# Where VectorE waits for TensorE's far-sample matmuls in the deformable convolution of a four-layer kernel

## The diff under test

The wait for `far_used` is moved from behind the branch into the end of its If arm. Where the flag is not set, VectorE then waits only for `hat_used`, which the last near matmul raises, before it reads PSUM pair "0". TensorE's Else arm still raises `far_used` by 72, and the other places that wait for this semaphore are unchanged.

```diff
@@ -1656,10 +1656,10 @@
                         dve.wait_ge(sem(f"far_hy{u % SLOTS}"), 64 * at(m, len(FAR) // SLOTS, u // SLOTS + 1))
                         dve.wait_ge(sem("far_hx"), 64 * at(m, TAPS, u // NT + 1))
                         dve.tensor_tensor(hy[u % SLOTS], hy[u % SLOTS], hx[0][:, PAD:PAD + N], ALU.mult).then_inc(sem("far_ready"), 1)
+                    dve.wait_ge(sem("far_used"), at(m, len(FAR), len(FAR)))
                 with dve.Else():
                     dve.drain().then_inc(sem("far_ready"), len(FAR))
                 dve.wait_ge(sem("hat_used"), at(m, HALVES, HALVES))
-                dve.wait_ge(sem("far_used"), at(m, len(FAR), len(FAR)))
                 released(dve.scalar_tensor_tensor(xc, psum["0"], const("b0"), ximg, ALU.add, ALU.add), "0")
                 dve.drain().then_inc(sem("ximg_free"), 1)
```

## The computation

```python
off = conv(x, offset_w) + offset_b                  # 9 taps, (dy, dx) per output pixel
py, px = base_y + dy, base_x + dx
sampled = bilinear_gather(x, py, px)                # zero outside the image
out = einsum('bchwk,ock->bohw', sampled, weight) + bias
...
x = x + out                                         # input of the next layer's norm
```

## Baseline

| | |
|---|---|
| median of 3 runs | 2342.63 us (2340.99 to 2352.11) |
| span of the profiled execution | 2532.1 us |
| PE busy | 1926.7 us (76%) |
| VectorE (DVE) busy | 1494.0 us (59%) |
| ScalarE (ACT) busy | 1039.0 us (41%) |
| chain that ended last | PE 33%, issue 19%, DVE 18%, ACT 6%, DVE's queue 5% |

### Its profile

How to read it: one execution, slowest core, us unless ns; L and a number is a source line. 1 busy time by engine, 2 the same in 40 slices (tenths; PEclk the granted TensorE clock), 3 DMA queues, 4 the chain that set the end, 5 groups by cost and what they waited for, 6 DMA issues and landing times.

```text
span 2532.1 us, 35891 instructions
## 1 busy us (share of the span) xinstructions
PE 1926.7 (76%) x10992; PEld 1518.5 (60%) x10992; DVE 1494.0 (59%) x3449; ACT 1039.0 (41%) x1773; POOL 555.5 (22%) x535
## 2 busy tenths in 40 slices
PE   4777878887688777877778876786778877768749
PEld 1665656566556565756646665565656666556636
DVE  2356545876357754777447763577547864485363
ACT  3134144525363162733546253642627335443323
POOL 0000112021213323032222312133230422232020
PEclk7889989988899889988889888998889988888969
DMA  7901952474446734584455844476344844431410
GB/s 250 198 1 42 210 150 76 110 170 136 123 137 162 199 101 127 146 184 142 117 145 158 187 138 122 135 178 182 101 132 146 192 132 126 128 122 55 129 35 9
DMA packets 259912, 337.51 MB, mean 133 GB/s; under 512 B 29552, under 2 KB 191840, under 8 KB 259424
## 3 DMA queue, kind: packets, MB, share of 16 engines
q1 hardware_dynamic: 243648, 297.70, 44.7%
q0 software_dynamic: 14336, 29.39, 4.2%
q10 hardware_dynamic: 1696, 7.66, 0.8%
HBM read 267.56 MB, written 67.08 MB: 132 GB/s over the span
## 4 chain that ended last, share of the span: by engine, by line
PE 33%; issue 19%; DVE 18%; ACT 6%; DVEq 5%; DMA 5%; SPq 4%; another core or an unknown queue 4%; POOL 3%; ACTq 2%; PEld 0%; PEldq 0%; POOLq 0%
PE pair L948 5%; PE pair L1067 4%; POOL gotten L808 2%; PE pair L935 2%; PE pair L1235 2%; PE pair L1225 2%; PE pair L1115 2%; DMA dist<-hats 2%; PE pair L1127 2%; PE pair L1075 2%; DVE dist L1642 2%; PE pair L861 2%; PE pair L881 2%; DVE nmax L1751 1%
## 5 line engine op out<-in xcount | busy, mean ns | idle before, releaser
L948 PE MATMUL pair<-dist,thirds 128*128 128x256 f32 (+6 forms) x1440 | 299.2, 360 | 66.7 <-DVE dist L1642 60.7
L948 PEld LDWEIGHTS pair<-dist,thirds 128*128 128x128 f32 x1440 | 259.5, 205 | 115.3 <-DVE dist L1642 61.2
L1067 PE MATMUL pair<-vt,dist 128*128 128x128 f32 x2048 | 270.7, 288 | 37.3 <-DVEq L1745 32.9
L1067 PEld LDWEIGHTS pair<-vt,dist 128*128 128x128 f32 x2048 | 256.2, 202 | 60.5 <-DVEq L1745 49.8
L1433 ACT ACTIVATE hidden_sb<-pair,wring 128x128 f32<-128x128 f32 x644 | 184.3, 367 | 234.8 <-PE pair L1115 135.2
L808 POOL DMA_INDIRECT gotten<-ys,row x224 | 226.0, 1009 | 128.1 <-issue 65.8
L1115 PE MATMUL pair<-turned_sb,wring 128*128 128x128 f32 x1288 | 193.1, 295 | 65.1 <-DVEq L1796 37.2
L1127 PE MATMUL pair<-wring,hidden_sb 128*128 128x128 f32 x1288 | 184.5, 288 | 71.6 <-DVE tnF L1764 35.9
L1115 PEld LDWEIGHTS pair<-turned_sb,wring 128*128 128x128 f32 x1288 | 172.8, 205 | 106.6 <-DVEq L1796 61.9
L1642 DVE TENSOR_TENSOR dist<-dist,prob 128x1024 f32<-128x1024 f32 x144 | 173.9, 1224 | 95.7 <-DMA dist<-hats 46.9
L1127 PEld LDWEIGHTS pair<-wring,hidden_sb 128*128 128x128 f32 x1288 | 169.3, 202 | 81.7 <-issue 65.8
(11 more groups left out here) (256 smaller groups left out, 3162.0 us busy)
## 6 DMA issues: line engine op xcount, KB each, us to landing
dist<-hats SPq DMA_DIRECT2D x576, 128.0 KB
wring<-wa SPq DMA_DIRECT2D x161, 321.0 KB
wring<-wb SPq DMA_DIRECT2D x161, 321.0 KB
prob<-hats SPq DMA_DIRECT2D x288, 128.0 KB
hats<-dist SPq DMA_DIRECT2D x40, 512.0 KB, 3.9
ys<-by SPq DMA_DIRECT2D x70, 256.0 KB, 2.3
blocks_sb<-xs SPq DMA_DIRECT2D x28, 512.0 KB, 6.7
blocks_sb<-xs SPq DMA_DIRECT2D x14, 448.0 KB, 8.0
```

Source lines behind the costliest of these rows:

```text
L948: last = pe.matmul(pair[0][:, a:b], z[k // 3 % 2][:, c, k % 3, :], rhs(a, b), start=bank not in opened, stop=final, skip_group_check=True)
L1067: last = pe.matmul(psum[bank][:, 0:P], prT[j % 2][:, t, :], vt[:, t, :], start=(t == 0), stop=(t == NT - 1))
```

## Timing with the edit

The edit saved 0.64% of the run time.

The changed kernel takes 2328.93 us (median of 20 runs, 2323.89 to 2335.82) against 2343.12 us for the kernel before in the same comparison (20 runs, 2334.87 to 2353.73). The ratio is 0.9936, 95% interval 0.9922 to 0.9950: faster by 0.64%, 15.0 us (11.7 to 18.3 us).

A forecast was written before the change was run, and what follows sets the result against it. The bound was the serial hand-over from TensorE's near matmuls through VectorE's PSUM read and statistics to L854. Gains of 9.7 us over eight images, about two thirds (6.5 us) counted, took 2342.6 us to 2336 us, range 2327 to 2346 us.

The forecast's parts named there:

- The bounds that were to remain: At VectorE's read of PSUM (L1663): end of near matmuls or VectorE's own branch then bounds it; gains 9.7 us in all.
- TensorE's drain released all eight reads: At L1663: TensorE's Else-arm drain L1003 released it in all eight images, after 29.4 us of VectorE idle time in total.
- the forecast gains of 0: Third and seventh image at L1663: gain 0; in the third VectorE itself drains at most 0.2 us before the read.
- The rival of a shifted instruction stream: VectorE's branch passage becomes slow in most images, L1663 starts later: about 2347 us, 0.2% more; no chance of its own.
- The size: Whole kernel: about two thirds of the 9.7 us at the hand-over reaches the end, 6.5 us or 0.3%, giving 2336 us.
- the 0.5% that was given 0.76: Whole kernel: time within 0.5% of before, chance 0.76; faster by over 0.5% 0.19, slower by over 0.5% 0.05.
- the discount: Only two thirds of 9.7 us counted: profiled branch passages longer (span 8% above timed), some transfers and GpSimd not starting earlier.
- The forecast's own way to a clear gain: At the hand-over: earlier start passed on in full and quick passages dominate, 13 us, 2330 us; no chance of its own.

The follow-up runs named there:

- the second comparison: The changed kernel, unedited, timed once more against the kernel before: 2323.55 us, ratio 0.9914 (0.9882 to 0.9946).

## Looking back

### Why the prediction was right in its mechanism and short in its size

**What made the kernel faster.** VectorE's read of PSUM behind the convolution waited until TensorE had passed through its branch. In six of the eight images this put the read 1.8 us behind TensorE's last near matmul on average (0.15 to 2.9 us in three traces), at a place where TensorE itself has nothing to do until that read and the statistics behind it are done. In the other two, the third and the seventh, VectorE's own branch held it longer. With the wait only in the far arm, the read starts 0.04 us behind the matmuls in the six, and TensorE's idle time before its next matmul (L854) falls, summed over the images, from 40.6, 44.3 and 41.9 us (three traces of the kernel before, mean 42.3) to 32.1 and 31.8 us (two traces of the changed kernel), 10.3 us less. Three runs carry this cause: with the wait left in its old place but TensorE's branch left out, the kernel took 0.9956 of the time before (0.9933 to 0.9979); with the wait moved just behind the read, 0.9961 (0.9939 to 0.9983); and 22.2 us of delay added at this hand-over made the changed kernel 20.8 us slower (medians of two comparisons; 24 us by their ratios).

**The bounds that were to remain: right.** The forecast was that the end of the near matmuls or VectorE's own branch would bound the read, with gains by image of 1.7, 0.6, 0, 1.6, 2.2, 2.0, 0 and 1.6 us, 9.7 us in all. Measured as TensorE's idle time before L854, mean before less mean after: 0.6, 1.7, -0.1, 1.8, 2.1, 1.8, 0.0 and 2.4 us, 10.3 us in all. The third and the seventh image gain nothing, as forecast. The sum agrees better than its terms: the first image was forecast 1.1 us too high, the second 1.1 us too low, for the gap left by TensorE's branch varies from one execution to the next. The forecast also says that TensorE's drain released all eight reads. In the third and the seventh image it had ended 0.2 to 0.8 us ahead of VectorE's own; the forecast gains of 0 there rest on the right reading. With VectorE's branch left out as well, the read starts within 0.05 us of the matmuls in all eight.

**The rival of a shifted instruction stream: did not come.** In it the edit shifts VectorE's instructions so that its passage through its branch becomes slow in most images, at 2347 us. It was slow in the same two images before and after, and in every variant that kept VectorE's branch and added no instructions behind it. With four more instructions there in each image, it was late in the third and the eighth instead, so which images are slow can move when instructions are added.

**The size: this step failed.** Of the 9.7 us of hand-over the forecast let about two thirds, 6.5 us or 0.3%, reach the end, since branch passages were thought longer in the profiled execution and some transfers and GpSimd work would not start earlier. The measured 15 us are more than twice that, and 0.64% lies beyond the 0.5% that was given 0.76. The range of 2327 to 2346 us held the time by 2 us; the second comparison's 2323.55 us lies outside it. Two terms were mis-sized. First, the discount had no ground. TensorE's compare-and-branch takes 3.3 to 3.9 us in the first recording of before and 3.3 to 4.5 us in the three later ones, so its passages were not longer there. And the hand-over is passed on in full: the stretches from the last near matmul to the next sampling stage are 11.7 us shorter in sum (mean of three traces 1730.2 us, of two 1718.6 us), 10.3 us of it hand-over, and the added delay of 22.2 us cost 20.8 us. Taking all of the 9.7 us would have given 2333 us. The forecast's own way to a clear gain, 13 us and 2330 us, came nearest, and in part by luck: the full passing on came true, but the two slow passages of VectorE stayed slow, and what filled the sum up lies elsewhere.

Second, a term was missing. The spans of the traces differ by 16.5 us (mean 2343.1 against 2326.6): 11.7 us in those stretches, 4.2 us in the sampling stages (546.5 against 542.4 us) and 0.6 us elsewhere. Behind most of the 4.2 us stands TensorE's granted clock. When it is at 0.5 (1.2 GHz) over the first 7 us of a sampling stage, that stage takes 3.5 us more. Over the third to the eighth image this occurs in none, four and two stages of the three traces of the kernel before, on average two, and in one stage (the third image's) of each trace of the changed kernel. In these stages the clock is at 0.5 from 6.0 to 6.6 us ahead of the stage. Before it fell, TensorE had idled 1.9 to 2.1 us, in a stretch that began 9.3 to 9.8 us ahead of the stage; in the undisturbed stages of these traces that stretch is missing, or begins only 7.4 to 7.6 us ahead. It does not decide alone: with the added delay such a stretch began 9.0 us ahead of the third image's stage, the clock fell behind it, and was back at 1.0 before the stage began.

**What stays open.** That the change itself makes the low clock rarer is suggested by five traces, not shown: the variants with an early read have one such image, none, one and none (TensorE without its branch, the late wait, VectorE without its branch, the added delay), and the kernel before has had none as well. Why the idle stretch ahead of a stage falls where it does was not followed, and no run held it fixed. Shown are the 10 us of the hand-over, about two thirds of the measured gain.

**What TensorE's passage through its branch consists of.** TensorE's compare-and-branch into the Else arm takes 3.3 to 3.9 us in every image of the first trace of before. VectorE's takes 0.06 to 0.07 us, with its first instruction in the arm some 0.5 us behind it in six images and 2.5 to 2.8 us behind it in two. The transfers in the traces show what TensorE waits for. In all nine traces with its branch, each of the 72 compare-and-branches has one 16 KB packet on the instruction queue q8, which starts 0.9 to 2.1 us after it and has landed after 1.8 to 3.0 us; the branch ends 1.1 to 1.5 us after the landing. With TensorE's branch and far arm left out, the same queue carries 90 packets instead of 105. The Trainium skill, "Runtime: NRT & Kernel Launch", section "Instruction fetch mechanics", states that a taken branch whose target is not in the window of instructions held near the engine forces a fetch of the target from memory before execution goes on. The traces agree: a fetch stands inside each of TensorE's branches, and in VectorE's two slow images a packet on the instruction queue q14 lands 1.3 to 1.5 us before the arm's first instruction. No run here changed the size of an arm and nothing else, so that the size decides is not shown.

### What to carry to other kernels

A wait that only one arm of a branch needs belongs into that arm: the untaken arm of another engine still costs its passage, here 1.8 us on average behind its last matmul, and a wait outside pulls that onto the path. To size such a change, take the engine's next bounds (here the end of the near matmuls and VectorE's own branch) image by image, and then ask whether the engine that ends the chain idles there: if it does, count the sum in full and discount nothing without a row that shows the slack. Record the kernel before more than once before reading sums over the whole span; one recording here was 190 us too long.

### What the runs showed of the hardware that was not expected

- The branch over the far arm is dear on TensorE's sequencer: 3.3 to 4.5 us for one compare-and-branch in nine traces, part of it under matmuls still running, with one 16 KB packet of instructions fetched within each. On VectorE the compare-and-branch took 0.06 to 0.07 us, and in two of eight images the arm's first instruction came 2.3 to 3.0 us after it instead of 0.5 us, in the same images of every trace of before and after.
- From the third image on, the granted clock at the start of a sampling stage is either 1.0 or 0.5 in the same kernel and even in the same execution (a mean of 1.00 and 0.51 over the 13.8 us around the start of the sixth and the seventh image's stage), and this makes 3.5 us for each image. Executions of the kernel before range over 24 us (2334 to 2358); up to four such stages, 14 us, were seen in one trace.
- One recording of a kernel (2532.1 us) can be 8% longer than its timed runs (2343 us), while three others of the same kernel span 2333.9 to 2352.8 us.
